# Reading the expert numbers on TensorE four at a time instead of eighteen at once

### What is the reference?

```python
x = x + xattn(layernorm(x), ctx, seg, ...)
# ffn of layernorm(x):
probs = softmax(h @ W_router)
top_w, top_idx = top_k(probs, 8);  top_w /= top_w.sum()
comb = sum(one_hot(top_idx, 64) * top_w[..., None], axis=1)
g = einsum('th,ehi->eti', h, W_gate);  u = einsum('th,ehi->eti', h, W_up)
out = einsum('eti,eih->th', silu(g) * u * comb.T[:, :, None], W_down)
x = x + out
```

### Which lines change?

The table of experts starts with four zeros instead of two. Where a pass of sixteen tiles began with one read of eighteen entries, it now begins with a read of four; four more (of the last tiles of the pass before, for their down products) are read after the gate and up products of the first slot, and four more after those of slots 3, 7 and 11. A pass so reads twenty entries in five places.

```diff
-        tabi = sb("tabi", [1, 2, NT + 4], I32)
+        tabi = sb("tabi", [1, 2, NT + QUAD], I32)          # QUAD = 4
...
-            V.memset(tabi[0:1, 0, 0:2], 0)
-            V.tensor_copy(tabi[0:1, 0, 2:NT + 2], tabr[:, 0, 0:NT])
+            V.memset(tabi[0:1, 0, 0:QUAD], 0)
+            V.tensor_copy(tabi[0:1, 0, QUAD:NT + QUAD], tabr[:, 0, 0:NT])
...
+            def fetch(n, q):
+                held[q] = entries(pe, 0, n * UNROLL + (q + 1) * QUAD, QUAD, NE - 1)
+
             def slot(n, j):
                 if j == 0:
-                    held["expert"] = entries(pe, 0, n * UNROLL, UNROLL + 2, NE - 1)
+                    fetch(n, 0)
...
                 if (t := tile_at(n, j, 0)) is not None:
-                    e = held["expert"][t + 2]
+                    e = held[t // QUAD][t % QUAD]
                     ...                                     # gate and up products
+                if j == 0 and not early_tile(n, -1):
+                    fetch(n, -1)
+                if j % QUAD == QUAD - 1 and j < UNROLL - 1:
+                    fetch(n, j // QUAD + 1)
...
                 if (t := tile_at(n, j, 2)) is not None:
-                    e = held["expert"][t + 2]
+                    e = held[t // QUAD][t % QUAD]
```

More of the change, by code:

```diff
@@ L36 @@
 UNROLL = 16
+QUAD = 4
 NT = -(-((NTOK * TOPK - NE) // P + NE) // UNROLL) * UNROLL
```

### Where does the old version spend its time?

How to read it: one execution, slowest core, us unless ns; L and a number is a source line. 1 busy time by engine, 2 the same in 40 slices (tenths; PEclk the granted TensorE clock), 3 DMA queues, 4 the chain that set the end, 5 groups by cost and what they waited for, 6 DMA issues and landing times.

```text
span 817.8 us, 14598 instructions
## 1 busy us (share of the span) xinstructions
PE 637.1 (78%) x3867; PEld 496.9 (61%) x3868; DVE 505.9 (62%) x1578; ACT 389.5 (48%) x1451; POOL 422.6 (52%) x451
## 2 busy tenths in 40 slices
PE   4899898889889888988514899999999999993000
PEld 4477666566566656665303788888888788883000
DVE  0667787777777777777571444445444545453996
ACT  1466656556565655656301455555555455551000
POOL 1222555556655555665563466667665766664221
PEclk9999999999999999999955999999999999997555
DMA  9998322222122222212466455555555555333981
GB/s 281 239 224 172 112 77 84 77 97 90 58 97 80 81 84 90 90 64 86 130 195 171 117 158 153 148 160 164 152 153 143 161 160 162 107 79 124 425 337 38
DMA packets 67381, 114.89 MB, mean 140 GB/s; under 512 B 13699, under 2 KB 53083, under 8 KB 64992
## 3 DMA queue, kind: packets, MB, share of 16 engines
q1 hardware_dynamic: 52000, 80.90, 35.0%
q0 software_dynamic: 15360, 33.74, 11.1%
HBM read 70.20 MB, written 52.76 MB: 150 GB/s over the span
## 4 chain that ended last, share of the span: by engine, by line
PE 33%; issue 7%; DVE 4%; DMA 3%; POOL 2%; DVEq 1%; SPq 0%; POOLq 0%; ACT 0%
PE pS L1039 7%; PE pE L1039 7%; PE pY L1056 5%; PE pM L1056 5%; PE pT L1031 3%; DVE scratch L869 3%; PE pQ L1031 2%; POOL rows L459 2%; PE pZ L1046 1%; PE pR L1046 1%; DMA wdn<-in_w_down 1%; DVEq L59 1%; DMA parts<-scratch,idt 1%; DMA wgu<-parts 1%; SPq L404 0%
## 5 line engine op out<-in xcount | busy, mean ns | idle before, releaser
L512 POOL DMA_INDIRECT parts<-scratch,idt x192 | 188.1, 979 | 120.9 <-issue 75.9
L459 POOL DMA_INDIRECT rows<-wdn,slots x120 | 118.0, 984 | 41.9 <-issue 32.8
L850 DVE TENSOR_SCALAR idt<-xt,skip 128x1 int32<-128x1 f32 x192 | 41.0, 213 | 154.5 <-ACT act_ L607 154.5
L480 POOL TENSOR_TENSOR wdn<-wdn 128x256 f32<-128x256 f32 x64 | 47.0, 734 | 138.2 <-DVE wdn L703 137.6
L579 ACT ACTIVATE wdn<-pS,wdn 128x128 f32<-128x128 f32 x256 | 90.3, 374 | 0.0
L1039 PE MATMUL pE<-wgu,xtT 128*128 x384 | 80.1, 332 | 0.0
L1039 PE MATMUL pS<-wgu,xtT 128*128 x384 | 79.6, 330 | 0.0
L933 PEld LDWEIGHTS pS<-wdn 128*128 128x128 f32 x512 | 68.0, 193 | 14.6 <-issue 10.9
L918 PE MATMUL pQ<-wdn 96*128 96x512 f32 x128 | 73.7, 658 | 0.4 <-ACT wdn L572 0.4
L933 PE MATMUL pS<-wdn 128*128 128x128 f32 x512 | 68.0, 276 | 0.0
L987 PE MATMUL pY<-wdn 128*128 128x256 f32 x256 | 66.8, 383 | 0.3 <-ACT wdn L550 0.3
(11 more groups left out here) (181 smaller groups left out, 1413.6 us busy)
## 6 DMA issues: line engine op xcount, KB each, us to landing
xt<-rows SPq DMA_DIRECT2D x192, 129.0 KB, 2.2
wgu<-in_w_gu SPq DMA_DIRECT2D x16, 768.0 KB, 3.9
wgu<-parts SPq DMA_DIRECT2D x12, 1024.0 KB, 18.5
rows<-xt SPq DMA_DIRECT2D x8, 1032.0 KB, 10.1
wdn<-parts SPq DMA_DIRECT2D x4, 1024.0 KB, 27.7
parts<-scratch,idt POOLq DMA_INDIRECT x192, 3.0
wdn<-in_ctx SPq DMA_DIRECT2D x16, 128.0 KB, 2.0
wgu<-in_w_o SPq DMA_DIRECT2D x1, 2048.0 KB, 10.2
```

Of the source, the lines that this page charges most:

```text
L459: nc.gpsimd.indirect_dma_start(rows.ap(), bass.IndirectOffsetOnAxis(ap=slots[:, a, k:k + 1], axis=0), outrow[a][:, k, :], None).then_inc(S ...
L480: nc.gpsimd.tensor_tensor(qs[:, gg % 2, :, LAT:P], ropet[:, 0], ropet[:, 1], ALU.add).then_inc(S["rope_set"][gg], 1)
L512: nc.gpsimd.indirect_dma_start(parts.ap(), bass.IndirectOffsetOnAxis(ap=idt[:, t % XB:t % XB + 1], axis=0), yt[:, p, :], None, bounds_chec ...
```

### How fast was the old version?

| | |
|---|---|
| time, median of 3 runs (lowest, highest) | 818.11 us (816.19, 818.16) |
| the profiled execution's own time | 819.94 us |
| its span | 817.8 us |
| TensorE busy over the span | 637.1 us (78%) |
| VectorE, ScalarE, GpSimd busy | 505.9, 389.5, 422.6 us |
| mean granted TensorE clock | 0.929 of full speed |
| expert stage in the profile | about 451 to 745 us |

### Faster or slower?

The edit saved 1.7% of the run time.

| | before | after |
|---|---|---|
| time, median (lowest to highest) of 4 runs each | 817.42 us (816.19 to 818.16) | 803.71 us (802.55 to 804.22) |
| ratio, 95% interval | | 0.9826 (0.9805 to 0.9846) |
| profiled execution: its own time, its span | 819.94, 817.8 us | 802.55, 800.3 us |
| TensorE busy | 637.1 us | 635.8 us |
| mean granted TensorE clock | 0.929 | 0.932 |

The account below looks back on a forecast made before the run. The prediction took TensorE to bound the expert stage at 1.42 us a tile; savings at eleven pass heads, 10.4 + 2.6 = 13 us, gave 805 us, range 799.5 to 816.

Parts of the forecast that it names:

- TensorE sets the pace at 1.42 us a tile, and nothing else takes over: Expert stage: tiles follow every 1.42 us without idle time; GpSimd, the busiest other engine, can store one every 1.28 us.
- A head costs about 1.0 us of visible reading and 0.55 us of jump: Pass heads: typically 1.55 us idle behind a jump back, 1.0 us without; the 0.55 us for the jump stays.
- The sequencer is some 0.5 us ahead of the array: TensorE's queue: a 0.5 us lead makes eighteen reads cost 1.5 us, four 0.33 us, covered between products.
- About 0.4 us of idle time is left at a head of the loop: Loop heads after the change: 0.55 + 0.33 - 0.5 leaves about 0.4 us idle in place of 1.55 us.
- The sum: All eleven heads: nine save 1.15 us each, two save 1.0 us plus 0.3 us of restart, 13 us together.
- The way to a slower kernel: Reads at heads and mid-pass: zero lead makes the kernel some 14 us slower, 832 us; chance of slower by over 0.3% 0.12.

### Why was the prediction right?

The main cause of the measured 13.7 us (817.42 to 803.71 us, ratio 0.9826 with an interval of 0.9805 to 0.9846) is that TensorE no longer runs dry at the head of a pass while its sequencer reads eighteen numbers: the idle time there that no semaphore explains fell from 17.0 to 0.2 us in the traces. One read of eighteen took 1.6 to 1.9 us, a read of four takes 0.33. That it was the number of entries read there is shown by putting sixteen of them back at the head, which left a ratio of only 0.9964 to the kernel before, on a chip where that took 823.77 us.

Point by point:

- *TensorE sets the pace at 1.42 us a tile, and nothing else takes over.* Right. With all reads taken out of the passes, every tile between the first and the last few but one kept 1.42 us, and the kernel took 800.3 us. Stores held TensorE up once, by 0.56 us, in the kernel before as well.
- *A head costs about 1.0 us of visible reading and 0.55 us of jump.* Right as a sum for the kernel before: the distance of two down products across a head is 2.67 us at the loop's entry and 3.23 in the mean behind the jump back. But the jump was sized too high. It takes about 0.4 us of the sequencer's time, since the read behind it starts that much later against the products; the rest is that most of the reads behind a jump take longer themselves (1.80 to 1.93 us in seven of nine, against 1.66 at the entry). With no reads the jump added nothing, and with a read of four and no jump a head kept 1.42 us as well; together the two are seen.
- *The sequencer is some 0.5 us ahead of the array, a number costs 0.083 us, so a read of four (0.33 us) vanishes between products.* Right. The read of four was timed at 0.33 us; the one of eighteen at 1.6 to 1.9 us, a little above the 1.5 of the prediction. At the loop's entry before the change, a read of 1.66 us made the next transpose 1.15 us late, so 0.5 us was covered; behind a jump some 0.1 us is left of that. Behind the gate and up products the cover is larger, about 1.0 us: twelve numbers read there at once, in 0.85 to 1.15 us, cost 0.13 us or so in their tile in seven passes and nothing in four; twenty-four, in 1.7 to 2.0 us, cost 0.7 to 1.1 us. Reading all numbers twice, four at a time and in nine places a pass, took 803.8 us, no more than once.
- *About 0.4 us of idle time is left at a head of the loop, besides 0.3 us of slower starts.* The idle time was sized too high, by way of the jump: 0.4 + 0.33 - 0.5 makes 0.2 us, and the first transpose of a head starts 0.22 us late. The slower starts are there, 0.25 us with the tile behind the head. One of them is the hidden transpose, which begins 0.75 us behind the gate and up products (539.57 to 540.32) in place of 0.65. Whether the second read, which now stands between the two, has a part in it is not shown: in the kernel before, without a read there, it was 0.71 us.
- *The sum: nine heads at 1.15 us, two at 1.3 us, 13 us.* Measured from the eighth down product to the last: 14.0 us. The nine gave about 1.3 us each, since less idle time was left than the sum had, and the two 1.2 us.
- *The way to a slower kernel: a read waits until the array is dry.* It doesn't. Behind the reads of four in mid-pass the changed kernel keeps its 1.42 us in every pass of the loop, while by that account each of these reads would have cost 0.5 us.

By the Trainium skill ("Advanced Engine Details and Errata", Sequencer Loop), a control instruction is executed in the sequencer's own code, and other engine instructions can be read and queued meanwhile. Here nothing was seen to pass a read: the transposes at a head use none of its numbers, and still the first one behind a jump started 0.15 to 0.2 us behind the end of the long read each time, after up to 1.7 us of idle time. The measurement decides. The Trainium skill ("Advanced Engine Details and Errata", Control Flow Timing) has a compare-and-branch at about 108 ns; here the jump back of the loop put the read behind it about 0.4 us later, and the measurement decides for the jump as a whole. The Trainium skill ("Runtime: NRT & Kernel Launch", Instruction fetch mechanics) says that a taken branch whose target is not among the instructions at hand has to wait for them to be fetched; no run here shows whether part of the 0.4 us is that.

The profiles alone would have given 17.5 us. Of these, 3.9 us lie ahead of the eighth tile of the stage. Its first seven tiles took 1.5 us less, as a spell at the lower clock of 1.2 GHz fell into them in the trace before and not in the one after; that does not go by the reads, since with none in the passes these tiles took longer still, 12.8 us against 11.5 before. And the down weights landed 2.4 us later in the trace before. Of that the cause stays open: it was so in both kernels that read sixteen or more numbers at the first head, and the medians do not show it.

Open, too, is why one read of the same length takes longer in some passes than in others (twelve numbers in mid-pass 0.85 to 1.15 us), and the step from sixteen to eighteen numbers at a head: at the loop's entry 0.40 us more between the down products (2.27 to 2.67 us), where eight to sixteen cost 0.07 us each. It lies in the read itself, which took 1.13 us with sixteen numbers and 1.66 with eighteen. No run read seventeen or eighteen elsewhere.

### What carries over to other kernels?

Work that only TensorE's sequencer does (here reading registers and jumping) was free as long as it fitted into the time that the engine still had queued; only the excess was paid. So cut it into portions below that lead and put each behind the longest products, rather than reduce its total; and keep portions away from places where the lead is already used, as behind a loop's jump. Size the gain from the pauses marked "issue" times their number, and check the cadence between them. The profile times the reads themselves if asked for the table that they read, so that price and lead need not be guessed.

### What did the runs show of the hardware?

- A read from SBUF into registers on TensorE's sequencer took 0.33 us for four numbers, 0.59 for eight, 0.85 to 1.15 for twelve, 1.11 to 1.41 for sixteen and 1.60 to 1.93 for eighteen (single ones more: up to 0.70 for four and 0.83 for eight). It is seen only beyond what is queued. The Trainium skill ("Runtime: NRT & Kernel Launch", Instruction fetch mechanics) has about 200 ns for a register read from HBM; no run here read from there.
- The sequencer's lead covered about 1.0 us behind the gate and up products, 0.4 to 0.5 us at a head without a jump and 0.1 us behind the loop's jump.
- A loop's jump back was invisible with no reads beside it, and put a read behind it about 0.4 us later.
- Numbers seventeen and eighteen lengthened a read by about 0.5 us together, as much as the eight before them; the cause was not looked for.
